# Normalised tokens turned by DMA instead of TensorE, and gate/up chunks loaded ahead of down weights, in an eight-core transformer layer

**Trace summary.** The page is one execution under the profiler, slowest core; times in us unless marked ns, Lnnn a source line. Parts: engine busy times, 40 slices in busy tenths (PEclk is TensorE's granted clock), DMA queues, the critical chain, the costliest instruction groups (busy, mean ns, idle before and its releaser), DMA issues.

```text
span 1498.2 us, 23174 instructions; the slowest of 8 cores (1493.1 to 1498.2 us)
## 1 busy us (share of the span) xinstructions
PE 1458.8 (97%) x8702; PEld 696.6 (46%) x8702; DVE 687.1 (46%) x1167; ACT 402.5 (27%) x436; POOL 110.6 (7%) x198
## 2 busy tenths in 40 slices
PE   5899999999989999999999999999999999999997
PEld 2344555555544445444444444444444444444443
DVE  0354677777764455322354221454222354222387
ACT  0101999999972025100000010000101000010022
POOL 7000000000001000201000111000011000110000
PEclk9999999999999999999999999999999999999999
DMA  9970121111149920877303777402777502767123
GB/s 141 182 117 15 30 30 28 24 25 29 16 69 252 196 47 15 131 122 112 57 1 52 118 116 111 69 1 43 121 110 109 82 1 41 113 108 120 29 103 123
DMA packets 40715, 120.13 MB, mean 80 GB/s; under 512 B 3872, under 2 KB 12192, under 8 KB 39072
## 3 DMA queue, kind: packets, MB, share of 16 engines
q0 software_dynamic: 33568, 98.68, 42.6%
q1 hardware_dynamic: 7040, 19.97, 4.0%
HBM read 208.91 MB, written 8.39 MB: 145 GB/s over the span
## 4 chain that ended last, share of the span: by engine, by line
PE 89%; DVE 4%; DMA 3%; issue 1%; POOL 1%; ACT 0%; DVEq 0%; ACTq 0%; POOLq 0%
PE Bk L637 41%; PE Bk L671 15%; PE Po L378 9%; PE Bk L531 7%; PE Pq L391 7%; PE Ps L354 4%; PE Bk L232 3%; PE Bk L225 3%; DMA Xf<-x 2%; DVE X L733 2%; DVE Tmp L730 1%; DMA Woa<-wo 1%; DVE Stat L586 1%; PE Bk L425 1%; PE Pt L522 0%
## 5 line engine op out<-in xcount | busy, mean ns | idle before, releaser
L637 PE MATMUL Bk<-Xb,Wg 128*128 128x512 bf16 x1408 | 318.3, 379 | 0.0
L637 PE MATMUL Bk<-Xb,Wu 128*128 128x512 bf16 x1408 | 318.3, 379 | 0.0
L671 PE MATMUL Bk<-Wd,At 128*128 128x512 bf16 x1408 | 304.5, 379 | 0.0
L455 ACT ACTIVATE ExpT<-Ps 128x1024 bf16<-128x1024 f32 x288 | 284.6, 1023 | 35.2 <-PE Ps L354 24.1
L701 DVE SCALAR_TENSOR_TENSOR At<-Bk,Su,Gs 128x512 bf16<-128x512 f32 x88 | 66.1, 751 | 440.3 <-PE Bk L637 437.3
L681 ACT ACTIVATE Gs<-Bk,Sg 128x512 bf16<-128x512 f32 x88 | 60.5, 687 | 763.3 <-PE Bk L637 763.3
L671 PEld LDWEIGHTS Bk<-Wd,At 128*128 128x128 bf16 x1408 | 137.7, 98 | 166.2
L637 PEld LDWEIGHTS Bk<-Xb,Wu 128*128 128x128 bf16 x1408 | 137.7, 98 | 166.0
L637 PEld LDWEIGHTS Bk<-Xb,Wg 128*128 128x128 bf16 x1408 | 137.5, 98 | 165.8
L378 PE MATMUL Po<-ExpT,Vst 64*128 64x512 bf16 (+3 forms) x1536 | 152.1, 324 | 0.4 <-DVE AoT L483 0.3
L730 DVE TENSOR_TENSOR Tmp<-Bk,SdB 128x512 f32<-128x512 f32 x128 | 88.2, 689 | 89.2 <-PE Bk L671 89.0
(11 more groups left out here) (72 smaller groups left out, 753.9 us busy)
## 6 DMA issues: line engine op xcount, KB each, us to landing
Wg<-wg POOLq DMA_DIRECT2D x44, 512.0 KB, 10.5
Wu<-wu POOLq DMA_DIRECT2D x44, 512.0 KB, 12.7
Wd<-wd POOLq DMA_DIRECT2D x44, 512.0 KB, 6.8
Wq<-wq POOLq DMA_DIRECT2D x16, 512.0 KB, 6.2
X<-xt SPq DMA_DIRECT2D x4, 2048.0 KB, 27.2
out<-X SPq DMA_DIRECT2D x7, 1024.0 KB, 3.9
Xf<-x POOLq DMA_DIRECT2D x12, 512.0 KB, 53.4
Woa<-wo POOLq DMA_DIRECT2D x4, 1536.0 KB, 20.8
```

The source lines that it names most:

```text
L455: a.activation(ExpT[n % R][:], Ps[n % 2][:], AF.Exp, bias=np.float32(EXPB), scale=np.float32(0.125)).then_inc(s_e, 1)
L637: mm = t.matmul(out[:], w[:, dc * 128:(dc + 1) * 128], Xb[:, dc * NO + th * 512: dc * NO + (th + 1) * 512], start=(dc == 0), stop=(dc == 15))
L671: mm = t.matmul(Bk[4 + k % 4][:], At[s][:, tt * 128:(tt + 1) * 128], Wd[s][:, fq * 512:(fq + 1) * 512], start=(s == 0), stop=(s == GRP - 1))
```

**Starting point.**

| | us |
|---|---|
| median of 3 runs | 1502.24 (1501.71 to 1741.54) |
| the profiled execution: its time | 1499.78 |
| its span, slowest of 8 cores | 1498.2 (cores 1493.1 to 1498.2) |
| TensorE busy | 1458.8 (97%) |
| TensorE transposes, 128 of 128x128 | 218 to 220 ns each, 552.5 to 583.7 us |
| VectorE busy | 687.1 (46%) |
| ScalarE busy | 402.5 (27%) |

**Task.**

```python
# x: (4, 2048, 2048)
x = layernorm(x + attention(x, Wq, Wk, Wv, Wo))      # 32 query heads, 8 key/value heads, causal, rotary
gate = silu(((wq_gate - 128) * s_gate[:, None]) applied to x)    # hidden width 5632, int32 weights
up   = ((wq_up - 128) * s_up[:, None]) applied to x
x = layernorm(x + ((wq_down - 128) * s_down[:, None]) applied to (gate * up))
```

**Change tried.** The 128 TensorE transposes, their identity matrix, and the 16 copies from PSUM are gone. Each normalised tile is turned by one DMA transpose on SP's queue from `Xn` straight into `Xb`; SP issues them in tile order, and a tile's normalisation waits for the transpose that read its `Xn` buffer two tiles before. `SEQ` starts with three chunks of the first token half, then the same three of the second half; the first needs tiles 0 to 3, and the fourth step tiles 4 to 7. The first down-weight load waits for all eight transposes. After that a chunk's iteration on GpSimd's queue loads gate and up ahead of down (before: down ahead of gate and up), and VectorE dequantises them in that order. The load of `SdB` follows the transposes on SP's queue.

```diff
-SEQ = [(0, 0), (1, 0), (0, 1), (1, 1)] + [(c, th) for c in range(2, NH) for th in range(2)]
+SEQ = [(c, th) for th in range(2) for c in range(3)] + [(c, th) for c in range(3, NH) for th in range(2)]
...
         def pe_wo(t):
...
-                if k == 31:
-                    t.wait_ge(s_xba, 1)
                 pe_wo_tile(t, fq, tt, range(15 if k < 2 else 0, 16)).then_inc(s_y, 1)
-                if fq == 3 and tt >= 2:
-                    pe_tr(t, tt - 2)
...
         def act_wo(a):
             for tt in range(NT):
-                if tt >= 2:
-                    act_xb(a, tt - 2)
...
                 if tt >= 2:
-                    a.wait_ge(s_tp, 2 * (tt - 1))
+                    a.wait_ge(s_tr[tt % 2], 16 * (tt // 2))
...
         def pe_ffn(t):
             for q, (c, th) in enumerate(SEQ):
+                if q == 0 or q == 3:
+                    t.wait_ge(s_tr[0], 64 if q else 32)
+                    t.wait_ge(s_tr[1], 64 if q else 32)
                 if q < 2:
-                    t.wait_ge(s_xbv, 4 + q)
-                    t.wait_ge(s_xba, 4 + 2 * q)
-                if q == 2:
-                    t.wait_ge(s_xbv, 8)
-                    t.wait_ge(s_xba, 8)
+                    t.wait_ge(s_res, 24 + 6)
                 pe_gu(t, q, Wg[c % 3], s_dg, s_silu, Bk[2 * (q % 2)], s_g)
-                if q == 0:
-                    pe_tr(t, 6)
...
                 pe_gu(t, q, Wu[c % 3], s_du, s_a, Bk[2 * (q % 2) + 1], s_u)
-                if q == 0:
-                    pe_tr(t, 7)
...
         def dve_ffn(v):
...
-                if q == 1:
-                    dve_deq(v, Wd[0], s_wd[0], 1, s_dd)
+                if q == 0:
                     dve_deq_gu(v, 2)
                 if q == 3:
-                    dve_deq(v, Wd[1], s_wd[1], 1, s_dd)
-                if c >= 2 and th == 0:
-                    dve_deq(v, Wd[c % GRP], s_wd[c % GRP], g + 1, s_dd)
+                    dve_deq(v, Wd[0], s_wd[0], 1, s_dd)
+                if q == 4:
+                    dve_deq_gu(v, 3)
+                if c >= 3 and th == 0:
                     if c < NH - 1:
                         dve_deq_gu(v, c + 1)
+                    for n in ((1, 2, 3) if c == 3 else (c,)):
+                        dve_deq(v, Wd[n % GRP], s_wd[n % GRP], g + 1, s_dd)
...
         def _(g):
...
             g.wait_ge(s_y, 32)
+            g.wait_ge(s_tr[0], 64)
+            g.wait_ge(s_tr[1], 64)
             for c in range(NH):
+                n = c + 2
                 if c >= 1:
                     g.wait_ge(s_u, DONE[c - 1])
+                    if n < NH:
+                        g.dma_start(Wg[n % 3][:], wg_d[n]).then_inc(s_wg[n % 3], 16)
+                        g.dma_start(Wu[n % 3][:], wu_d[n]).then_inc(s_wu[n % 3], 16)
                 if c >= GRP:
                     g.wait_ge(s_dn, 32 * (c // GRP))
                 g.dma_start(Wd[c % GRP][:], wd_d[c]).then_inc(s_wd[c % GRP], 16)
-                n = c + 2
-                if c >= 1 and n < NH:
-                    g.dma_start(Wg[n % 3][:], wg_d[n]).then_inc(s_wg[n % 3], 16)
-                    g.dma_start(Wu[n % 3][:], wu_d[n]).then_inc(s_wu[n % 3], 16)
...
         def _(sy):
...
+            for tt in range(NT):
+                sy.wait_ge(s_xn, tt + 1)
+                sy.dma_start_transpose(
+                    Xb[:].rearrange("p (d t) -> p d t", t=NO)[:, :, tt * 128:(tt + 1) * 128],
+                    Xn[tt % 2][:]).then_inc(s_tr[tt % 2], 16)
             sy.wait_ge(s_y, 16)
             sy.dma_start(SdB[:], sd_d).then_inc(s_sd, 16)
```

More of the change, by code:

```diff
@@ L114, in build_program @@
     sd_d = nc.dram_tensor("sd", [128, D], F32, kind="ExternalInput").ap()
-    id_d = nc.dram_tensor("ident", [128, 128], F32, kind="ExternalInput").ap()
     ck_d = nc.dram_tensor("ck", [128, S], F32, kind="ExternalInput").ap()
@@ L134, in build_program @@
         Su = at("Su", 192, NH, F32)
-        Ident = at("Ident", 384, 128, BF16)
         Msk = at("Msk", 640, 256, BF16)
@@ L194, in build_program @@
             Pq = [ps.enter_context(nc.psum_tensor(f"Pq{i}", [128, 512], F32)) for i in range(2)]
-        with ExitStack() as ps:
-            Pt = [ps.enter_context(nc.psum_tensor(f"Pt{i}", [128, 1024], BF16)) for i in range(8)]
         s_scal, s_const, s_sd = (sem(n) for n in ("scal", "const", "sd"))
@@ L214, in build_program @@
             sem(n) for n in ("s", "e", "m", "pv", "qh", "wh", "nt", "norm"))
-        s_y, s_res, s_bn, s_ag, s_sq, s_rs, s_nb, s_xn, s_tp, s_xbv, s_xba, s_xf = (
-            sem(n) for n in ("y", "res", "bn", "ag", "sq", "rs", "nb", "xn", "tp", "xbv", "xba", "xf"))
+        s_y, s_res, s_bn, s_ag, s_sq, s_rs, s_nb, s_xn, s_xf = (
+            sem(n) for n in ("y", "res", "bn", "ag", "sq", "rs", "nb", "xn", "xf"))
+        s_tr = [sem(f"tr{i}") for i in range(2)]
         s_dg, s_du, s_dd, s_g, s_u, s_silu, s_a, s_dn, s_tm, s_ev, s_o, s_oh, s_out = (
@@ L486, in dve_attn @@
         def dve_attn(v):
-            v.wait_ge(s_const, 32)
+            v.wait_ge(s_const, 16)
             v.wait_ge(s_one, 1)
@@ L509, in dve_attn @@
             dve_norm(v, NP - 1, 1)
[L512 to L524, removed]
         def wo_rows(fq, dc):
@@ L535, in pe_wo @@
         def pe_wo(t):
-            t.wait_ge(s_const, 32)
             for k in range(32):
@@ L570, in act_wo @@
                              bias=Nb[:, tt:tt + 1], scale=Rstd[:, tt:tt + 1]).then_inc(s_xn, 1)
[L571 to L582, removed]
         def dve_stats(v, n, tt, fq):
@@ L621, in dve_wo @@
                 dve_mean(v, 0, tt, k + 1)
-                if tt >= 2:
-                    dve_xb(v, tt - 2)
                 dve_rstd(v, 0, tt)
@@ L626, in dve_wo @@
                     dve_deq_gu(v, tt // 2)
-            dve_xb(v, 6)
-            dve_xb(v, 7)
         def pe_gu(t, q, w, s_done, s_free, out, s_sig):
@@ L643, in pe_ffn @@
             for q, (c, th) in enumerate(SEQ):
+                if q == 0 or q == 3:
+                    t.wait_ge(s_tr[0], 64 if q else 32)
+                    t.wait_ge(s_tr[1], 64 if q else 32)
                 if q < 2:
-                    t.wait_ge(s_xbv, 4 + q)
-                    t.wait_ge(s_xba, 4 + 2 * q)
-                if q == 2:
-                    t.wait_ge(s_xbv, 8)
-                    t.wait_ge(s_xba, 8)
-                pe_gu(t, q, Wg[c % 3], s_dg, s_silu, Bk[2 * (q % 2)], s_g)
-                if q == 0:
-                    pe_tr(t, 6)
-                if q < 2:
-                    t.wait_ge(s_xbv, 5 + q)
-                    t.wait_ge(s_xba, 5 + 2 * q)
+                    t.wait_ge(s_res, 24 + 6)
+                pe_gu(t, q, Wg[c % 3], s_dg, s_silu, Bk[2 * (q % 2)], s_g)
                 pe_gu(t, q, Wu[c % 3], s_du, s_a, Bk[2 * (q % 2) + 1], s_u)
-                if q == 0:
-                    pe_tr(t, 7)
                 if c % GRP != GRP - 1 or th == 0:
@@ L698, in dve_ffn @@
                     v.wait_ge(s_dn, 32 * g)
-                if q == 0:
-                    v.wait_ge(s_tp, 16)
                 v.scalar_tensor_tensor(At[c % GRP][:, th * 512:(th + 1) * 512], Bk[2 * (q % 2) + 1][:],
@@ L783, in _ @@
             g.dma_start(Msk[:], msk_d).then_inc(s_const, 16)
-            g.dma_start(Ident[:], id_d).then_inc(s_const, 16)
             for p in range(NP):
@@ L898 @@
         "sd": np.ascontiguousarray(np.tile(s_d[None, :], (128, 1))),
-        "ident": np.eye(128, dtype=np.float32),
     }
```

**Predicted.** TensorE was taken to bound the kernel, waiting for nothing from 465.8 us on. Eight turns removed (-7.1 us) plus 1.2 us of waiting gave about -6 us: 1497 us expected, between 1493 and 1524.

**Outcome.** Run time stayed within half a per cent, down by 0.47%.

| | us, median | ratio to before, 95% interval |
|---|---|---|
| before, beside the changed kernel | 1502.03 (1501.35 to 1741.54, 6 runs) | |
| changed kernel | 1495.21 (1493.37 to 1689.63, 6 runs) | 0.9953 (0.9939 to 0.9968) |

The change is worth 6.8 us by the medians (7.1 us by the ratio), clear of noise. The upper ends of the ranges are executions in which some cores had a lower TensorE clock; the ratio leaves them out.

What follows compares the result with a forecast made beforehand.

Steps and rivals of the forecast that it cites:

- the eight turns: In TensorE's chain from the output projection on: each takes 0.89 us between products, so removing eight takes away 7.1 us.
- The wait for the transposes: Added before the gate products: at 7 us a landing the fourth tile is 1.2 us late, the last in time.
- one landing T: Time for one tile's DMA transpose to land, taken as 2 to 6.8 us from plain transfers on the same queue.
- two deadlines: Tiles 0 to 3 must be there when the output projection ends, 569.9 us; tiles 4 to 7 at 590.6 us.
- Down weights third in line: Behind gate and up loads, landing 12.7 us after issue, the eleventh chunk's still come about 1 us before needed.
- The slip that the prediction allowed for: Down weights coming too late for the down stage would cost a few us in three stages.
- The strongest way to slower: Turning in small pieces lands each tile only after 27.2 us; the last is 79 us late, the time 1574 us.

**Why the prediction was right, and where its sum was off.**

**The turns were on the path, all 7.1 us of them.** The prediction said that TensorE waits for nothing from the output projection on, so that the eight turns of 0.89 us each are time in its chain and don't fill gaps. That is the main cause of the result. From the first product of the output projection to the last of the down stages the median core took 1022.6 us before and 1015.5 after, 7.1 less, and whole runs took 6.8 less (1502.03 to 1495.21). With the DMA transposes alone, all orders left as before, the kernel took 0.9961 of the time before and the same 1015.5 us from product to product, and TensorE waited on no core. With the new orders alone and the turns still on TensorE, it took 1.0007 of the time and 1023.4 us.

**The wait for the transposes was mis-sized, and is zero.** The prediction had no row of a transpose. From plain transfers on the same queue it took 2 to 6.8 us a tile, summed at 7, and had the fourth tile 1.2 us late: about -6 us net, 1497 us. Measured, a transpose lands in 4.3 to 5.6 us (median 4.4), the fourth tile had landed 2.3 us ahead of the first gate product and the last 9.4 us ahead of the step that needs it. That term falls away, and the sum is the whole 7.1.

**The form of that term was wrong too, which the size hid.** The prediction let two tiles pass through the queue side by side, each pair costing one landing T and one normalisation, and put the last landing at 561 + 4T. With the measured T = 4.4 that is 578.6 us by the profile before, and 581.2 us on the changed kernel's slowest core, which started the output projection 2.6 us later. There the last transpose had landed at 583.7 us. Part of these 2.5 us is the pace of the products that feed the normalisations: two of them take 6.9 us, where the sum gave a pair 6.5. The queue has a rate too, which shows under more load: with three transposes for each tile, 24 of them went out in 61.8 us, 2.57 each. By landings alone that kernel would have been an estimated 5 us slower than the changed one, by a rate of 2.45 us a transpose an estimated 22 us; it was some 29 us slower, 3.8 us of it in slower matmuls behind TensorE's two waits. So at three times the traffic the transposes hold TensorE up, and with one for each tile they are hidden.

**A way for lateness to reach TensorE was overlooked.** The prediction counted two deadlines, tiles 0 to 3 at the first step and tiles 4 to 7 at the fourth. There is a third between them: the eighth normalisation waits for a transpose, the first Silu stands behind it on ScalarE, and behind that, on VectorE, the dequantising of the third chunk. The new order of chunks makes this deadline, as it wants the third chunk at the third step and no longer at the fifth; with the new orders alone TensorE waited 0.6 us there. With three transposes for each tile it waited 7.7 us there, and so no longer at the fourth step, where the last tile would have kept it about as long (an estimated 7.4 us). In the changed kernel this is the tightest of the three: the third gate chunk's dequantising ends at 584.8 us, and the third step starts at 586.1, 1.3 us later.

**Down weights third in line: right.** The prediction had down weights land 12.7 us after issue and the eleventh chunk's come about 1 us before TensorE needs them. Their landing went from 6.8 to 10.7 us, the margin in the first down stage was 2.8 us, and VectorE's wait for them went from 4.4 to 133.3 us, none of it on the path. The slip that the prediction allowed for was seen once, with the new orders alone and turns on TensorE: one core of eight waited 0.5 us for a down chunk.

**The strongest way to slower didn't come about.** It had each tile land only after 27.2 us, as the longest transfers on the same queue do, for a time of 1574 us; the measured landing is 4.4 us. The Trainium skill (VectorE: DVE Perf Modes, The three transpose paths) gives 1309 ns for one 128x128 block turned by DMA; read as a rate it would make an estimated 21 us of a tile's 16 blocks. The traces don't agree with that reading: 16 blocks in 2.57 us is 0.16 us a block when transposes follow one another, and a whole tile landed in 4.4 us.

**What to carry to other kernels.**

Where one engine is the whole chain, work is worth its own duration there. Move it to an engine or queue that can hide it, and list the deadlines that it gets: 7.1 us of turns bought 7.1 us here because eight transposes at 2.6 us fit between normalisations that are 3.4 us apart on average. Count such a stream by its rate as well as by its latency, and follow what stands behind its waits on in-order engines: the tightest deadline of the changed kernel, met by 1.3 us, was not the data itself but a dequantising two engines on. Reordering loads that TensorE doesn't wait for brought nothing here (1.0007 of the time); it moved idle time from one place in the queue to another.

**What the runs showed of the hardware.**

- A DMA transpose of 128x2048 bf16 within on-chip memory, SP's queue: 4.3 to 5.6 us from issue to landing with one at a time for each tile, and 2.57 us each, 204 GB/s, when 24 follow one another (16 of these write rows without gaps, 8 write blocks of 128 columns that lie apart). The Trainium skill (DMA: Bandwidth & Descriptors, Latency and other measured facts) states 261 GB/s for transposes with a non-contiguous middle dimension; the runs here show less.
- The eight transposes put some 16,500 packets under 512 B into the trace (3,872 before, 20,368 after), and TensorE still didn't wait between 552 and 584 us, where they ran.
- Where TensorE had to wait 16.4 and 7.7 us, it came back slower. The granted clock of core 1 in the kernel with three transposes for each tile (stretch, its length, us that TensorE was busy, matmuls, mean granted clock, DMA share, GB/s):

```profile
540.00:570.00 30.00, 30.00 (x141) 1.00 0.51 82
570.00:590.00 20.00, 3.59 (x17) 0.65 1.12 208
590.00:605.00 15.00, 15.00 (x64) 0.89 1.11 207
605.00:620.00 15.00, 7.32 (x25) 0.77 1.04 192
620.00:640.00 20.00, 20.00 (x94) 1.00 0.71 150
```

Means below 1 are a mix of the two levels, 2.4 and 1.2 GHz. In finer stretches the granted clock is 0.50, the lower level, from 589.5 to 593 us and from 614 to 617, and 1.00 from 594 and from 618 us on. Each of the two waits cost some 2 us more in the first 16 matmuls behind it (5.44 and 5.64 us instead of 3.62), so these stalls of the engine in the chain were dearer than their length. The wait of 0.6 us in the kernel with the new orders alone was not: the 16 matmuls behind it took 3.61 us.
